# Part of the causal mask moved into spare contraction rows of the score product, the separate mask product cut to 96 columns per lane

## The diff under test

Rows 97 to 127 of the stacks, which no product read before, get constants once, in 24 transfers issued by SyncE ahead of the first stacking transfers. On the key side they hold the mask's rows for queries 96 to 126 (for the first 128 keys of a sequence; zeros for the others), on the query side an identity in the columns of queries 96 to 126 of the first block. The score product now contracts over 128 rows instead of 97, and so adds the mask for these 31 queries itself; query 127 of the block needs none. The mask product writes queries 0 to 95 of each lane, 192 columns instead of 256. TensorE waits once, ahead of the first chunk, for the new transfers.

```diff
+                sp.wait_ge(const_ready, 4)
+                sp.wait_ge(cleared, 1)
+                sp.wait_ge(other_cleared, 1)
+                for b in range(2):
+                    for seq in range(2):
+                        block, behind = slice(seq * SEQ, seq * SEQ + P), slice(seq * SEQ + P, (seq + 1) * SEQ)
+                        for keys, cols in ((block, slice(P, SEQ)), (behind, slice(0, P))):
+                            sp.dma_start(k_stack[b][ROWS + 1:P, :, keys].bitcast(F32),
+                                         mask_st[ROWS:P - 1, cols].unsqueeze(1).to_broadcast([P - 1 - ROWS, GROUPS, P])).then_inc(mask_rows_ready, 16)
+                        for g in range(GROUPS):
+                            sp.dma_start(q_stack[b][ROWS + 1:P, g, :, block].bitcast(F32),
+                                         ident[ROWS:P - 1, :].unsqueeze(1).to_broadcast([P - 1 - ROWS, LANES, P])).then_inc(mask_rows_ready, 16)
 
                 stacks = first_stacks()
                 for c in range(chunks):
...
                 def score_unit(c, m):
 
                     b, u = divmod(m, UNITS)
-                    rows = slice(0, ROWS + 1)
+                    rows = slice(0, P)
...
                     last = pe.matmul(by_lane, keys, q[rows, g, lanes, queries], start=True, stop=(u >= 8), skip_group_check=True)
                     if u < 8:
-                        last = pe.matmul(by_lane[:, :, 0:P], ident_b[:], mask_ts[:, lanes, :], start=False, stop=True, skip_group_check=True)
+                        last = pe.matmul(by_lane[:, :, 0:ROWS], ident_b[:], mask_ts[:, lanes, 0:ROWS], start=False, stop=True, skip_group_check=True)
                     last.then_inc(scores_done, 1)
...
                 pe.wait_ge(ones_ready, 32)
+                pe.wait_ge(mask_rows_ready, 16 * 2 * 2 * (2 + GROUPS))
                 step(0, 0)
```

More of the change, by code:

```diff
@@ L333, in first_and_attention @@
         const_ready, cleared, ones_ready = s.sem("const_ready"), s.sem("cleared"), s.sem("ones_ready")
+        mask_rows_ready = s.sem("mask_rows_ready")
         v_cleared, other_cleared = s.sem("v_cleared"), s.sem("other_cleared")
```

## The program it belongs to

```python
scores = jnp.einsum('bhse,bhte->bhst', Q, K) * scale
causal = jnp.tril(jnp.ones((S, S), bool))
scores = jnp.where(causal[None, None], scores, -1000000000.0)
attn = jax.nn.softmax(scores, axis=-1)
ctx = jnp.einsum('bhst,bhtd->bhsd', attn, V)
```

## The kernel as it stood

| | |
|---|---|
| time, median of 3 runs | 979.71 us (977.4 to 981.52) |
| the profiled execution's own time | 980.29 us |
| its span on the chip | 978.3 us |
| TensorE (PE) busy | 926.0 us, 95% |
| weight loads (PEld) busy | 729.7 us, 75% |
| VectorE (DVE) busy | 697.6 us, 71% |
| ScalarE (ACT) busy | 531.6 us, 54% |
| GpSimd (POOL) busy | 511.0 us, 52% |
| mask products (L1071) | 256 times, mean 285 ns, 72.9 us busy |
| score products (L1069) | 384 times, mean 412 to 422 ns, 159.7 us busy |

### Its profile

The page is one execution under the profiler, slowest core; times in us unless marked ns, Lnnn a source line. Parts: engine busy times, 40 slices in busy tenths (PEclk is TensorE's granted clock), DMA queues, the critical chain, the costliest instruction groups (busy, mean ns, idle before and its releaser), DMA issues. The chain is left out here.

```text
span 978.3 us, 25174 instructions
## 1 busy us (share of the span) xinstructions
PE 926.0 (95%) x7588; PEld 729.7 (75%) x7594; DVE 697.6 (71%) x3195; ACT 531.6 (54%) x1248; POOL 511.0 (52%) x685
## 2 busy tenths in 40 slices
PE   4689999999999989999999889999999999999997
PEld 4356565666666666666666569999999999989996
DVE  5868989877878768887787835555555554568887
ACT  2573555555655546555665645555555555564442
POOL 9342443577777767767776725444444444431010
PEclk9699999999999999999999999999999999999999
DMA  9486463554555554443442042222222221248884
GB/s 246 123 255 212 172 214 116 141 150 133 159 154 143 145 145 132 131 135 116 134 139 85 19 114 67 66 64 67 66 67 64 66 67 53 76 154 218 234 224 132
DMA packets 139765, 127.12 MB, mean 130 GB/s; under 512 B 17338, under 2 KB 121908, under 8 KB 139636
## 3 DMA queue, kind: packets, MB, share of 16 engines
q1 hardware_dynamic: 116336, 68.94, 25.9%
q0 software_dynamic: 20592, 56.43, 18.4%
q10 hardware_dynamic: 2708, 0.15, 0.2%
HBM read 57.15 MB, written 42.60 MB: 102 GB/s over the span
## 5 line engine op out<-in xcount | busy, mean ns | idle before, releaser
L1464 DVE CUSTOM_DVE_ANT_0 att_masked_st<-att_m_ps,att_mask_st 128x128 bf16<-128x128 f32 (+1 forms) x1024 | 308.6, 352 | 82.7 <-PE att_m_ps L1046 38.2
L858 ACT ACTIVATE att_probs<-att_t_ps 128x512 f32<-128x512 f32 x384 | 229.5, 599 | 187.7 <-PE att_t_ps L1071 151.4
L1706 POOL DMA_INDIRECT y_scratch<-moe_y,moe_row_now x136 | 131.2, 965 | 153.8 <-DVE moe_y L1960 111.3
L666 POOL DMA_INDIRECT slot_x<-xs,att_slot_now x128 | 127.8, 998 | 71.6 <-PE att_t_ps L1071 39.2
L1954 DVE TENSOR_TENSOR moe_hidden<-moe_gate,moe_up_ps 128x352 f32<-128x352 f32 x136 | 70.9, 521 | 111.5 <-ACT moe_gate L1881 109.1
L1881 ACT ACTIVATE moe_gate<-moe_gate_ps 128x352 f32<-128x352 f32 x136 | 63.1, 464 | 97.1 <-PE moe_up_ps L1766 97.1
L1783 PE MATMUL moe_y_ps<-w_down,moe_hidden_t 128*128 (+1 forms) x816 | 114.0, 276 | 1.5 <-DVE moe_y L1960 1.2
L673 POOL TENSOR_SCALAR_AFFINE_SELECT att_probs<-att_probs 128x512 f32<-128x512 f32 x128 | 83.7, 663 | 41.4 <-PE att_t_ps L1069 22.9
L1783 PEld LDWEIGHTS moe_y_ps<-w_down,moe_hidden_t 128*128 128x128 f32 (+1 forms) x816 | 101.8, 191 | 3.0 <-issue 2.7
L1464 DVE DVE_READ_ACCUMULATOR2_ANT att_row_max<- 128x1 f32 x1024 | 84.3, 82 | 0.1
L1069 PE MATMUL att_t_ps<-att_odd_stack,att_k_stack 97*128 97x512 f32 x192 | 80.6, 422 | 3.5 <-DMA att_odd_stack<-att_neg_max 3.5
(11 more groups left out here) (269 smaller groups left out, 2097.7 us busy)
## 6 DMA issues: line engine op xcount, KB each, us to landing
att_k_stack<-att_qk_parts POOLq DMA_DIRECT2D x96, 128.0 KB
slot_x<-xs POOLq DMA_DIRECT2D x17, 516.0 KB, 3.6
xs<-slot_x SPq DMA_DIRECT2D x34, 258.0 KB, 2.9
xs<-xn_scratch SPq DMA_DIRECT2D x32, 256.0 KB
mlp_rows<-y_scratch POOLq DMA_DIRECT2D x16, 512.0 KB, 5.4
even_stack<-att_qk_parts SPq DMA_DIRECT2D x192, 32.0 KB
att_odd_stack<-att_qk_parts SPq DMA_DIRECT2D x192, 32.0 KB
first_words<-in_L_attn_hidden_states SPq DMA_DIRECT2D x8, 512.0 KB, 8.0
```

Source lines behind the costliest of these rows:

```text
L666: pool.indirect_dma_start(env["slot_x"][:], bass.IndirectOffsetOnAxis(ap=slot_now[c.parity][:, col:col + 1], axis=0), xs[c.parity][:, t, k ...
L858: act.activation(probs[:, m % PT, :], t_ps[m % 2][:], ACT.Exp).then_inc(exp_done, 1)
L1464: last = dve.tensor_tensor_reduce(out=masked_st[m % 2][:, part], in0=m_ps[m % 2][:, part], in1=mask_st[:, SEQ - width:], scale=1.0, scalar ...
L1706: pool.indirect_dma_start(env["y_dram"][:], bass.IndirectOffsetOnAxis(ap=row_now[q.parity][:, t:t + 1], axis=0), y[c.parity][:], None).the ...
```

## Measured

Slower: a run takes 6.0% more time than it did.

| | before | after |
|---|---|---|
| time, median of 4 runs each | 978.56 us (977.29 to 981.52) | 1036.97 us (1035.64 to 1041.71) |
| ratio to before | | 1.0597, 95% interval 1.0569 to 1.0626 |
| span of the profiled execution | 978.3 us | 1033.6 us |
| first score product starts | 84.4 us | 146.4 us |
| last score product starts | 563.5 us | 618.1 us |

By the medians the kernel became 58 us slower. The spans of the two profiled executions, 55.3 us apart, say where: the first score product starts 62.0 us later, the stretch from the first to the last score product is 7.4 us shorter (479.1 to 471.7 us), and what follows the last one is 0.7 us longer (414.8 to 415.5 us): 62.0 - 7.4 + 0.7 = 55.3 us.

A forecast was written before the change was run, and what follows sets the result against it. The prediction took TensorE to bound the attention stage (busy 466 of 476 us); 4 us gained on mask products, nothing for contraction rows or transfers, summed to -4 us: 975.8 us, 971.5 to 980.5 in 8 of 10 cases.

The forecast's parts named there:

- the term for the new transfers: SyncE's queue, 23.4 to 37.7 us: 24 transfers at 0.43 to 0.6 us take 10.3 to 14.4 us and just fit.
- The strongest way to end slower: SyncE's queue: 512-byte pieces hold it 1 us per transfer, first store and attention about 9 us late, 986 us; slower: 0.10.
- The gain in the score products: Attention stage on TensorE: 256 mask products each lose 27 ns, at most 6.8 us; 4 us kept.
- the 60%: Attention stage: estimated share of the at most 6.8 us from narrower mask products that is kept, giving 4 us.
- TensorE then waits longer for VectorE's row maxima: Ahead of some maximum products TensorE already waits (0.22 us in one); there the 27 ns only lengthen that wait.
- The 31 more contraction rows: Score product on TensorE, 512 columns kept: the added rows should add no time to it or its weight load.
- TensorE's wait for the constant rows: TensorE's new wait at 84 us, ahead of the scores, finds the new transfers long landed.

## Review

### Why the prediction was wrong

**The main cause.** The kernel went from 978.6 to 1037.0 us because each of the 24 new transfers runs between 31 partitions and keeps only about one DMA engine of 16 busy. They hold SyncE's queue for 79 us, and the first store of the transposed tokens behind them goes out 64 us late (102.08 us instead of 37.71). ScalarE waits 63.7 us for that store, TensorE waits behind ScalarE, and the first score product starts 62.0 us late. With one row more in each transfer (32 partitions, pieces, source and products as changed) they held it for 17.5 us and the kernel took 975.5 us; with one row fewer (30 partitions) a transfer took 0.86 us on the queue instead of 3.2. So it is the number of partitions, not the size of the pieces, the repeated source or the first row.

The Trainium skill, page DMA: Bandwidth & Descriptors, section Why a DMA increments its semaphore by 16 and not by 1, says that a copy is spread over the largest number of engines, up to 16, that divides the outermost size on both sides. By that rule 31 partitions use 1 engine, 30 use 15 and 32 use 16. The traces agree: a DMA share of 0.07 (1 of 16 is 0.0625) while only the 31-row transfers ran, and 0.86 and 0.60 us on the queue for 30 and 32 rows. The traces do not name the engine of a packet, and no other partition counts were run.

**The step that failed** is the term for the new transfers. The prediction priced them at 0.43 us each, the time of a load into 128 partitions on the same queue, to 0.6 us, and concluded that all 24 just fit into the queue's idle time between 23.4 and 37.7 us. They took 3.3 us each, 79 us in all. Less the 14.3 us of idle time that is 65 us, close to the 64 us by which the store was late. The time on the queue was taken as nearly a constant of the queue, though two stores right behind that idle time had held it for 4.31 us in the kernel before. In the changed kernel the queue took the first two new transfers at 0.9 us each and was then done with each only after the one before it had landed, so it went at the pace of their data: 62 KB at 21 GB/s, 3.0 us.

**The strongest way to end slower was the right path, with another reason and at the wrong size.** The prediction named it among its rivals: transfers that hold SyncE's queue for 1 us each, a first store and stacking transfers some 9 us late, 986 us. It put that down to many pieces of 512 bytes, but with the same pieces between 32 partitions a transfer took 0.60 us. The queue was held for 3.3 us each and the store was 64 us late. What the price of 1 us left out was the partition count, which the diff shows: `P - 1 - ROWS` is 31.

**The gain in the score products came about nearly as forecast.** The prediction took 27 ns for each of 256 mask products, 6.8 us at most, and kept 60% of it by an estimate, 4 us. With the products as changed and no transfers at all, the kernel ran at a ratio of 0.9961 to the kernel before: 3.8 us, with an interval of 1.8 to 5.9, too wide to confirm the 60%. The 27 ns are there: in the traces before and with the narrower mask product, the start of a product of probabilities and values follows that of the mask product after 214 and 186 ns, that of a projection after 121 and 93 ns. Over all 256 mask products these distances lost 6.0 us. The prediction argued that a part is lost because TensorE then waits longer for VectorE's row maxima: the waits of the weight loads for maximum products sum to 29.9 us before and 32.0 us without the transfers. That is in line with it, but compares two single executions. In the kernel without the transfers the first score product also started 1.6 us later than before (86.0 us against 84.4), for which no cause is shown.

**The 31 more contraction rows cost nothing that shows.** With the same query stack, the score product over 128 rows takes 389 to 505 ns (median 400), over 97 rows 389 to 505 ns (median 401); its weight load takes a median of 189 ns in both. The kernel with 128 rows and no transfers is faster than the one with 97.

**TensorE's wait for the constant rows did no harm,** as forecast, though for another reason. The prediction had the rows long landed at 84 us, the old start of the scores. The last of them landed only at 104.7 us, but the row maxima that the first score product needs came only at 146 us, as all of that stage was held up. This part came out right by luck.

The account of the spans: the first score product 62.0 us later, the stretch of the score products 7.4 us shorter, the rest 0.7 us longer, 55.3 us in all. With the 24 transfers but the products as before, one run took 1044.0 us, 65.5 us above the kernel before, and the changed kernel 1037.0 (1035.6 to 1041.7): the transfers make up all of the loss, and the products give back a part, whose size one run can't tell.

### What to carry to other kernels

Before a transfer is priced, count the partitions on both of its sides: with 31 a transfer kept about one DMA engine busy, at 21 GB/s; with 30 or 32 it took about a quarter or a fifth of that time on its queue. Here one row more, overwritten afterwards, brought the kernel from 1037.0 to 975.5 us. What is put ahead in a queue can delay all that stands behind it in that queue (here a store, by 64 us), so a one-time setup of constants must be held against the first store or load behind it, not against the moment at which the constants are needed.

### What the runs showed of the hardware that was not expected

- A transfer from SBUF to SBUF of 62 KB in pieces of 512 bytes between 31 partitions took 2.9 to 3.3 us on the queue, as a median by kind; with 30 partitions (60 KB) 0.86 us, with 32 partitions (64 KB) 0.60 to 0.61 us.
- The queue took only two such 31-row transfers ahead of their data: the first two went out in 1.81 us, and from the third on it was done with each 0.1 to 1.1 us after the one before it had landed.
- With no work between 66 and 100 us, TensorE's granted clock was 0.50, the lower of its levels, 1.2 GHz; it was 0.61 over the window from 100 to 120 us, in which the work came back, and 1.00 from 120 to 200 us. Over the stretch of the score products it was 1.00 again.
